# Attention slots with TensorE's weighted values in three groups and the maxima in pairs

## The diff under test

TensorE's order in a slot changes; no instruction is added or taken away and the order of the other engines stays. `weighted_values` 0 and 1 now stand together after the first maxima, `weighted_values` 2 follows the denominators directly, `weighted_values` 3 stays last, and the maxima scores go in pairs, (4, 5) ahead of `project_keys` and (6, 7) behind it.

```diff
--- before.py
+++ after.py
@@ -970,35 +970,29 @@
                     scores_a(b, p, 1)
                     scores_b(b, p, 0)
                     scores_b(b, p, 1)
+                    if ahead:
+                        maxima_scores(b, p + 1, (0, 1))
                     if outputs:
                         weighted_values(b, p - 1, 0)
-                    if ahead:
-                        maxima_scores(b, p + 1, (0, 1))
+                        weighted_values(b, p - 1, 1)
                     if p == 1 and prior:
                         pe.wait_ge(q_lo_ready, at(b, NP, 3))
                         output_projection(b - 1)
                     scores_a(b, p, 2)
                     scores_b(b, p, 2)
                     if ahead:
-                        maxima_scores(b, p + 1, (2,))
+                        maxima_scores(b, p + 1, (2, 3))
                     if outputs:
                         denominators(b, p - 1, project)
-                    if ahead:
-                        maxima_scores(b, p + 1, (3,))
+                        weighted_values(b, p - 1, 2)
                     scores_a(b, p, 3)
                     scores_b(b, p, 3)
+                    if ahead:
+                        maxima_scores(b, p + 1, (4, 5))
                     if project:
                         project_keys(b, p + 2)
                     if ahead:
-                        maxima_scores(b, p + 1, (4, 5))
-                    if outputs:
-                        weighted_values(b, p - 1, 1)
-                    if ahead:
-                        maxima_scores(b, p + 1, (6,))
-                    if outputs:
-                        weighted_values(b, p - 1, 2)
-                    if ahead:
-                        maxima_scores(b, p + 1, (7,))
+                        maxima_scores(b, p + 1, (6, 7))
                     if project:
                         project_queries(b, p + 2)
                     if outputs:
```

## The computation

```
h = _layernorm(x) * (1 + ca) + sa
q, k, v = (h @ Wq, h @ Wk, h @ Wv)  # each reshaped to (b, s, 16, 64)
scores = jnp.einsum('bqhd,bkhd->bhqk', q, k) * SM_SCALE + bias
attn = jax.nn.softmax(scores, axis=-1)
out = jnp.einsum('bhqk,bkhd->bqhd', attn, v).reshape(b, s, H * DK)
x = x + ga * (out @ Wo)
h = _layernorm(x) * (1 + cb) + sb
x = x + gb * _L0_ffn_ref(h, L0_ffn_Wg, L0_ffn_W1, L0_ffn_W2, L0_ffn_W3)
```

## The kernel as it stood

| what | value |
|---|---|
| time, median of 3 (range) | 1389.09 us (1387.93 to 1391.8) |
| the profiled execution: its time, its span | 1386.12 us, 1384.2 us |
| granted TensorE clock, mean | 0.936 |
| busy over the span: PE, DVE, ACT, POOL | 89%, 70%, 48%, 51% |
| 200 to 1000 us (attention), of 800 us: PE, DVE busy | 776.22 us, 606.98 us |
| 647.60 to 661.40 us, of 13.80 us: PE, DVE busy | 13.80 us, 11.82 us |
| queries placed for the scores, issue to landing, median | 2.4 us |
| wait of PE for the exponentials in slot 2 of a batch (at 624.37 us) | 2.55 us |

### Its profile

The page is one execution under the profiler, slowest core; times in us unless marked ns, Lnnn a source line. Parts: engine busy times, 40 slices in busy tenths (PEclk is TensorE's granted clock), DMA queues, the critical chain, the costliest instruction groups (busy, mean ns, idle before and its releaser), DMA issues. The chain is left out here.

```text
span 1384.2 us, 22794 instructions
## 1 busy us (share of the span) xinstructions
PE 1232.2 (89%) x5660; PEld 731.3 (53%) x5660; DVE 971.4 (70%) x2528; ACT 659.1 (48%) x1060; POOL 709.8 (51%) x470
## 2 busy tenths in 40 slices
PE   4889999999999999999999999999999565299992
PEld 2354446445544644464455446444644365299991
DVE  5568885887688588858876885788587455266665
ACT  3536564556455455646563554555455111144440
POOL 1026664665466456636654663657366167444441
PEclk9689999999999999999999999999999755599996
DMA  7634543545354355434543442554353341222226
GB/s 206 207 93 94 132 102 86 124 116 117 85 125 107 79 122 132 100 89 116 125 107 95 115 117 69 133 123 108 88 130 71 90 167 48 67 59 65 63 65 193
DMA packets 111937, 149.82 MB, mean 108 GB/s; under 512 B 16493, under 2 KB 56317, under 8 KB 111769
## 3 DMA queue, kind: packets, MB, share of 16 engines
q1 hardware_dynamic: 107528, 139.99, 40.9%
q0 software_dynamic: 4320, 8.92, 1.9%
HBM read 34.59 MB, written 14.56 MB: 36 GB/s over the span
## 5 line engine op out<-in xcount | busy, mean ns | idle before, releaser
L542 POOL TENSOR_TENSOR half_sum<-probs 128x1024 f32<-128x1024 f32 x128 | 304.0, 2375 | 340.1 <-ACT probs L595 340.1
L714 DVE CUSTOM_DVE_ANT_0 ps<-ps,bias_qk 128x512 f32<-128x512 f32 x512 | 349.8, 706 | 87.8 <-PE ps L901 87.5
L595 ACT ACTIVATE probs<-ps 128x1024 f32<-128x1024 f32 x256 | 255.5, 1021 | 96.4 <-DVE ps L725 96.3
L938 PE MATMUL ps<-probs,v_sb 128*64 128x512 f32 x1024 | 276.5, 620 | 3.9 <-DVE o_sb L741 3.9
L725 DVE TENSOR_TENSOR ps<-ps,bias_kq 128x218 f32<-128x218 f32 (+1 forms) x512 | 194.9, 436 | 98.3 <-PE ps L921 77.8
L901 PE MATMUL ps<-kab,qa 128*128 128x512 f32 x512 | 212.7, 454 | 4.1 <-DVE row_max L714 1.9
L547 POOL TENSOR_TENSOR key_sum<-half_sum 128x512 f32<-128x512 f32 x128 | 186.5, 1457 | 57.8 <-PE ps L952 44.3
L901 PEld LDWEIGHTS ps<-kab,qa 128*128 128x128 f32 x512 | 91.2, 188 | 227.0 <-issue 123.9
L909 PE MATMUL ps<-qa,kab 128*128 128x512 f32 x512 | 161.7, 417 | 19.4 <-ACT probs L595 19.4
L921 PE MATMUL ps<-qb,kab 128*128 128x512 f32 x512 | 152.8, 400 | 0.0
L531 POOL TENSOR_TENSOR residue<-sums,inv_sum 128x512 f32<-128x512 f32 x64 | 81.9, 1280 | 84.0 <-ACT inv_sum L612 84.0
(11 more groups left out here) (170 smaller groups left out, 1846.1 us busy)
## 6 DMA issues: line engine op xcount, KB each, us to landing
kab<-k_hi SPq DMA_DIRECT2D x128, 256.0 KB, 3.8
qa<-q_hi SPq DMA_DIRECT2D x256, 128.0 KB, 2.4
kab<-k_lo SPq DMA_DIRECT2D x128, 128.0 KB, 3.6
qb<-q_lo SPq DMA_DIRECT2D x128, 128.0 KB
rows<-rows_dram SPq DMA_DIRECT2D x71, 65.0 KB, 1.9
y_in<-y_dram SPq DMA_DIRECT2D x8, 512.0 KB, 5.1
bias_qk<-line_bf_dram SPq DMA_DIRECT2D x1, 3584.0 KB, 14.7
w_raw<-w SPq DMA_DIRECT2D x8, 352.0 KB, 6.3
```

The source lines that it names most:

```text
L542: nc.gpsimd.tensor_tensor(half_sum[:, :], pr[:, 0:2, :].rearrange("p t s -> p (t s)"), pr[:, 2:4, :].rearrange("p t s -> p (t s)"), ALU.ad ...
L595: nc.scalar.activation(probs[:, p % 2, h, kt:kt + 2, :], ST[:, kt:kt + 2, :], ACT.Exp).then_inc(p_ready, 1)
L714: nc.vector.tensor_tensor_reduce(out=MX[:, i % 2, :], in0=MX[:, i % 2, :], in1=bias_qk[:, (2 * p + h) % H, off:off + S], scale=1.0, scalar ...
L938: ins = nc.tensor.matmul(PV[rows(h), :], v_sb[:, kt, n * DK:(n + 1) * DK], probs[:, p % 2, h, kt, :], start=kt == 0, stop=kt == NT - 1)
```

## Measured

Change in run time: +12.7%.

The changed kernel takes 1563.9 us (median of 4 runs, 1563.16 to 1569.08) against 1388.51 us for the kernel before: a ratio of 1.1266 (95% interval 1.1235 to 1.1297), 12.7% slower. The forecast was 1440 us, in a range of 1412 to 1460 us: the direction was right, the size was not.

The account below looks back on a forecast made before the run. The prediction took TensorE as nearly the bound in an ordinary slot of 13.53 us. Its terms, 1.8 + 0.3 - 1.0 = 1.1 us over about 46 slots' worth, gave 51 us more: 1440 us, range 1412 to 1460.

Parts of the forecast that it names:

- 1.8 + 0.3 - 1.0 = 1.1 us more: Ordinary slot: last scores 1.8 us later, 0.3 us more wait for the queries' transfer, 1.0 us less after the last scores.
- 46 such slots: Whole kernel: slots 1 and 2, the first and the last two counted less, leaving about 46 slots' worth at 1.1 us.
- Two groups fewer save 0.2 us each: TensorE's changes between matmul kinds: about 0.1 us each, 0.2 us a group, so two groups fewer save 0.4 us a slot.
- The last scores come 1.8 us later, and from their end to the slot's end pass 4.7 us instead of 5.7 us: TensorE, slot's tail: 2.0 us of weighted values move ahead of the last scores, about 0.2 us of switches go there.
- The queries' transfer lands 2.6 us into the slot, so maxima 0 waits 0.3 us: Slot's head: maxima 0 comes about 2.3 us in, its queries land 2.6 us in, so another 0.3 us is waited.
- Slot 2 of each batch loses nothing: Slot 2 already waits 2.55 us for the exponentials, which the moved group of weighted values fills: no loss.
- Slot 1 loses about half: Slot 1 of each batch: about half the loss of an ordinary slot, which was put at 1.1 us.
- The rival, that VectorE is fed earlier and only the saved switches count (1364 us): VectorE, fed in pairs, runs ahead; tail waits vanish; 62 slots at 0.4 us less. Chance of faster by over 0.3%: 0.10.

## Review

### Why the forecast had the direction right and the size wrong

The main cause of the 175 us is that the end of the slot was emptied: two groups of weighted values left it, which had covered TensorE's wait for VectorE, and maxima 4 and 5 went ahead of the keys. So the keys' and the queries' transfers come close together, late in the slot, and TensorE, which now starts the next slot's maxima before any weighted values, stands still for them: 1.74 us in an ordinary slot, 88.8 us over the execution. With only the maxima put first, and the tail left as it was, the kernel took 1397.87 us (0.7% more than before); with only the tail changed, 1515.59 us (9.2% more); with both, 1563.9 us (12.7% more). No run moved the weighted values without maxima 4 and 5 or the other way round from the kernel before; undoing either in the changed kernel gave back much of the loss (75 us with weighted values 2 back in the tail, 61 us with the keys first again).

The forecast for an ordinary slot was 1.8 + 0.3 - 1.0 = 1.1 us more. The rows give 1.7 + 1.7 - 0.9, which is 2.6 us of the 2.7 us measured (13.53 to 16.21 us): the last unit of scores starts 3.47 us later, of which 1.74 us are the wait for the transfer, and the time from the last near bias to the slot's end fell from 5.65 to 4.74 us. Two terms of three were right; the wait was put at 0.3 us. The forecast counted 46 such slots, which at 2.7 us would be 124 us; the rest of the 175 us is in the slots at the lower clock, in slot 2 and in the slot with the value projection.

- *Two groups fewer save 0.2 us each.* The rows fit this: a group of eight rows of weighted values takes 1.87 us to the next start, and two groups of four took 1.01 us each with about 0.1 us ahead of each. The saving was not measured by itself.
- *The last scores come 1.8 us later, and from their end to the slot's end pass 4.7 us instead of 5.7 us.* Right: without the wait for the transfer the last scores come 1.7 us later, and from the start of the last near bias (725.90) to the next slot's transposes (730.64) 4.74 us pass. This term, the main one of the forecast, is 0.8 us a slot in the changed kernel, as forecast.
- *The queries' transfer lands 2.6 us into the slot, so maxima 0 waits 0.3 us.* This is the step that failed. The forecast took the landing from the kernel before and did not ask whether the change moves what stands ahead of it in the queue. With the maxima first and the tail full the figure was good (0.27 us of wait). With the new tail the transfer was issued 0.8 us later in the slot, as the queue was still busy with the low keys, and took 3.1 us to land instead of 2.4 us: a wait of 1.74 us, and 88.8 us over the execution. Projecting the keys ahead of maxima 4 and 5 again cut the wait to 1.02 us and the time to 1503.25 us; putting weighted values 2 back ahead of the queries cut it to 0.95 us and the time to 1488.79 us.
- *Nothing was said of the clock.* TensorE's waits of 1.7 to 2.4 us were followed by stretches at a granted clock of 0.50 (1.2 GHz) in 28 of 62 slots, which cost some 35 us by an estimate (1.5 us in each of the 23 slots that nothing else held up); in the two kernels in which the weighted values filled that wait the mean clock was 0.936 and 0.937, against 0.915. The Trainium skill ("TensorE: Matmul & The Clock Gate", section "What's actually happening") has the clock gated by how busy the engine has been; the rows agree in that the lower level came, in these slots, behind stretches in which TensorE stood still. Yet the wait alone does not settle it: with VectorE's low queries ahead of the refinement TensorE waited even longer for this transfer (97.1 us in all), but the mean clock was 0.935 and only 9 slots were slow. Why a wait of 1.7 us drops the clock in one slot and not in the next stays open.
- *VectorE's instructions keep their length.* The refinement of the inverse took 2.70 us (median) instead of 1.39 us. In both kernels it ends 0.55 us after GpSimd's half_sum ends (661.44 against 660.88 us, 732.63 against 732.08 us). With the low queries ahead of it, it started 1.1 us later against half_sum and took 1.58 us; with the keys projected first it started 0.7 us later and took 2.00 us. Its end stayed 0.55 us behind that of half_sum each time: it is held up by the GpSimd instruction. With one operand of each instruction taken from PSUM in its place, two instructions of 0.7 us each, the kernel in which only the tail was changed went from 1515.59 to 1460.38 us. This collision was there before, but shorter, as half_sum started earlier against it. The Trainium skill ("SBUF — State Buffer", section "Who interferes with whom") states that a VectorE instruction with two SBUF inputs contends with a GpSimd instruction that reads SBUF, and that issue order decides which of the two blocks; the traces agree, as half_sum started first each time and the refinement was the one held up.
- *Slot 2 of each batch loses nothing.* Wrong: in the inner batches it went from 16.4 to 18.4 us. Its limit was the wait of 2.55 us for the exponentials, which the forecast took as fixed and would have filled. But the exponentials follow VectorE's first near bias, and this came 1.8 us later in the slot (6.68 us against 4.88 us), for the greater part because the refinement ahead of it took 2.69 us instead of 1.27 us. The third unit of scores came 2.1 us later with it. The wait for the transfer (2.4 us) was not what decided: without it, with only the tail changed, slot 2 took 18.2 to 19.9 us.
- *Slot 1 loses about half.* It lost 0.7 us, near enough. The slot with the value projection lost 6.0 us, most of all: it waited 2.35 us for the transfer, had a stretch at the lower clock, and waited 1.0 us for the low queries, which stand behind the refinement.
- *The rival, that VectorE is fed earlier and only the saved switches count (1364 us)*, did not come about: in the changed kernel VectorE waited 245 us for the scores, and 78 us before.

The costs overlap, so they do not add up one by one. In the order in which they were taken away: of 175 us, 48 us go when maxima 0 and 1 stand behind the weighted values, so that the wait for the transfer is filled and the clock stays up; 55 us go with the collision on VectorE that then shows; and 72 us are left. In the kernel of these 72 us (1460.38 us) the ordinary slot took 14.75 us, 1.2 us more than before; 0.8 us of this is what the emptied tail costs by the rows above, and the rest was not isolated. How the longer landing (3.1 us) comes about was not isolated either: while this transfer was in flight the transfer engines' busy share was 1.03 in the changed kernel (the measure can pass 1) and 0.76 before, which fits with the keys' transfers being in flight, but no run varied their bytes.

### What to carry to other kernels

Work that waits for nothing is worth most where another engine is being waited for; putting it together in fewer groups saved 0.4 us a slot here by the estimate, and the slot became 2.7 us longer all the same. When an order is changed, follow not only the engine itself but the transfers that its results feed: ask in which order they are issued, when the queue is free, and who needs the landed data first. A wait that was there before is no fixed gap to fill: ask whether what it waits for comes later too. If an instruction on another engine becomes longer without having been changed, suspect a collision; look for what runs beside it and whether their ends stay together.

### What the runs showed of the hardware

- A VectorE instruction on 128x512 float32 with both inputs in SBUF took 1.39, 1.58, 2.00 or 2.70 us (medians) when it started 1.54, 1.34, 0.92 or 0.22 us behind a GpSimd addition, and ended 0.55 us after it each time; two instructions of the same size with one input in PSUM took 0.68 and 0.70 us beside GpSimd additions. The GpSimd addition that followed took up to 1.64 us behind such a refinement, and 1.30 us at most where the refinement read PSUM.
- The same 128 KB transfer took 2.4 us from issue to landing (median) in the two kernels in which the first queries' transfer was issued 3.9 us behind the first keys' one, and 3.1 us in the six in which it was 3.2 to 3.3 us.
- A wait of TensorE of 1.7 us was followed by a granted clock of 0.50 in some slots and of 1.00 in others.
